# Row maxima negated on VectorE in place of GpSimd, with new slot numbers for all engines (graph network, one core)

## The chip, the cores and the metric

The program runs on one core of one Trainium2 chip. The metric is the device time of one execution in microseconds (us), as the median of several runs.

## What is computed

Four residual layers over x (16 graphs, 512 nodes, 64 features), each followed by a layer norm. The change touches only the second, a graph attention layer:

```python
def gat_layer(x, graph, W, b):
    h = x @ W
    s = jnp.einsum('bnd,bmd->bnm', h, h) * graph
    s = jnp.where(s == 0.0, NEG_INF, s)
    a = jax.nn.softmax(s, axis=2)
    return jnp.einsum('bnm,bmd->bnd', a, h) + b
heads = jax.vmap(lambda W, b: gat_layer(flow_x, graph, W, b))(Wh, bh)   # 8 heads of 128
...
out = gat_layer(x, graph, W_out, b_out)                                 # 1 head of 64
return jax.nn.leaky_relu(out, negative_slope=0.01)
```

The softmax subtracts each row's maximum. As ScalarE adds a bias in its exponential, what it needs is the negated maximum.

## The kernel before

Ahead of the attention layer stands layer 0 (to about 110 us), behind it layers 2 and 3 (from about 1030 us). Between them each engine runs the list of steps that `attention` writes out for it. The work comes in **pairs of heads** (a "unit" in the code, 8 per two graphs, 64 in all) and then 8 pairs of graphs of the output layer; each has four **tiles** of 128 query rows, so there are 288 tiles of two 128x512 score blocks. A hardware loop of 32 slots (two graphs, 8 pairs of heads) runs 7 times; the first two graphs and the output layer are written out.

A tile goes through these steps:

- TensorE `scores` (L1026 mask, L1036 products) into one of two bank pairs of PSUM
- VectorE `scale_max` (L784): multiplies the scores with the adjacency, writes E, and the row maximum to mx; two custom instructions, each with a small accumulator read behind it
- GpSimd `negate` (L458): negm = 0 - mx, 128x2
- ScalarE `exps` (L579): two exponentials with negm as bias, and the row sums
- VectorE `recip` (L795), 128x2
- GpSimd `norm` (L464): two multiplications of E by the reciprocal
- tiles 1 and 3 of a pair: TensorE `turn` (L1053) transposes into PSUM, ScalarE `probs_low` (L596) and VectorE `probs_high` (L803) copy out
- tile 0: ScalarE `high_0` (L588) and VectorE `low_0` (L764, 128x1024, both inputs in SBUF) split E into two halves of 16 bits; tile 2: GpSimd `halves_2` (L474, L477) does the same; `send` on SyncE (L313) transposes both by DMA

Once in a pair come TensorE `left` (L995 to L997), ScalarE `left_high` (L572) and VectorE `left_low` (L757) ahead of the scores; then TensorE `times_values` (L1071, L1080), ScalarE `u_high` (L601), VectorE `u_low` (L808), TensorE `head_out` (L1092), ScalarE `cat_small` (L608), VectorE `cat` (L815) and TensorE `add_h2` (L1102). Once in four pairs, with a new graph, GpSimd makes `double` and `values` (L444, L446, L452), SyncE transposes them (`turn_columns`, L304), and ScalarE `keep_high` (L615) and VectorE `keep_low` (L822) keep the sum.

The order of an engine's steps is set by the table LAG: a step of tile l (or of a pair, counted from its first tile) stands in slot l + int(LAG), and within a slot the steps are sorted by the fraction:

```python
first = s - int(LAG[name])
if first % every == 0 and low <= first < high:
    turns.append((LAG[name] % 1, n, len(turns), op, at, first // every))
```

So only the order on one and the same engine comes from the table; between engines there are semaphores. The buffers of a tile (E, mx, negm, rsum, rinv) are rings of 8.

Of the kernel before, what the change touches and what calls it, by code (L numbers as in the profile page):

```python
# [5 lines left out]
ALU = mybir.AluOpType  # L6
# [41 lines left out]

LAG = {

    "left": 1.8, "scores": 4.2, "turn": 7.8, "times_values": 12.65, "add_h2": 14.75,
    "head_out": 13.7, "rows": 12.15,

    "high_0": 8.95, "left_high": 2.55, "exps": 6.15, "probs_low": 8.3, "u_high": 13.25,
    "cat_small": 13.65, "keep_high": 16.3, "rows_sb": 11.8,

    "low_0": 9.0, "rows_low": 11.9, "left_low": 2.95, "recip": 6.75, "scale_max": 4.9, "probs_high": 8.7, "u_low": 13.45,
    "cat": 14.3, "keep_low": 18.7, "take_out": 14.15, "leaky": 15.9,

    "columns": 2.3, "send": 11.5,  # L60

    "halves_2": 8.1, "double": 0.05, "values": 4.9, "negate": 5.4, "norm": 7.25, "add_x": 19.45,
}
TAIL = 20
RING = 8
# [17 lines left out]
def loop(eng, first, end):  # L83

    with eng.Fori(first, end) as i:
        yield i


def build(nc, x, adj, net, wh, bh, w_out, b_out, w2, b2, w_self, w_nb, b3, out):
    with ExitStack() as ctx:  # L90
        def sb(name, shape, dt):
            return ctx.enter_context(nc.sbuf_tensor(name, shape, dt))
# [25 lines left out]
        zero = sb("zero", [P, 2], F32)  # L118
        mx = sb("mx", [P, RING, 2], F32)
        negm = sb("negm", [P, RING, 2], F32)  # L120
# [60 lines left out]
        S = {name: ctx.enter_context(nc.semaphore(name)) for name in SEMAPHORES.split()}  # L181

        def wait(eng, name, value):

            if isinstance(value, int) and value <= 0:
                return
            eng.wait_ge(S[name], value)
            if (eng is nc.gpsimd or eng is nc.sync) and not isinstance(value, int):
                eng.nop(nofuse=True)

        def wait_at_ends(eng, name, value):


            if isinstance(value, int):
                wait(eng, name, value)
# [18 lines left out]
        def slot(s, bodies):  # L214


            turns = []
            for n, (at, tile_ops, unit_ops, low, high) in enumerate(bodies):
                for ops, every in ((tile_ops, 1), (unit_ops, NB)):
                    for op, name in ops:  # L220
# [3 lines that stand above are left out]
            for *_, op, at, index in sorted(turns, key=lambda t: t[:3]):  # L224
                op(at, index)

        def attention(eng, tile_ops, head_ops, out_ops):


            far = 1 << 20  # L230
            for s in range(STEPS):
                slot(s, [(At("heads", 0), tile_ops, head_ops, 0, far)])
            for it in loop(eng, 1, B // 2):
                for s in range(STEPS):
                    slot(s, [(At("heads", it), tile_ops, head_ops, -far, far)])
            for s in range(NB * (B // 2) + TAIL):
                slot(s, [(At("heads", B // 2), tile_ops, head_ops, -far, 0),
                         (At("out", 0), tile_ops, out_ops, 0, NB * (B // 2))])
# [5 lines left out]
        def capped(value, most):  # L244
            return min(value, most) if isinstance(value, int) else value
# [124 lines left out]
        def _(pool):  # L370
# [23 lines left out]
            for e in (0, 1):  # L394
                r = HALF_ROWS[e]
# [55 lines left out]
                    wait(pool, "av_ps", at.ubase + u - 4)  # L451
                    pool.tensor_copy(XF[:, u // 4 % 2], of_graph(at, u)).then_inc(S["xf"], 1)  # L452

            def negate(at, l):
                r = l % RING
                wait_at_ends(pool, "s_exp", at.base + l - RING + 1)
                pool.wait_ge(S["s_max"], at.twice + 2 * l + 2)
                pool.tensor_tensor(negm[:, r, :], zero[:, :], mx[:, r, :], ALU.subtract).then_inc(S["s_neg"], 1)  # L458

            def norm(at, l):  # L460
                r = l % RING
                wait(pool, "s_rec", at.base + l + 1)
                for e in (0, 1):
                    last = pool.tensor_scalar(E[:, r, e, :], E[:, r, e, :], rinv[:, r, e:e + 1], P_SCALE,  # L464
                                              ALU.mult, ALU.mult)
                last.then_inc(S["s_norm"], 1)
# [14 lines left out]
            def add_x(at, u):  # L481
                pool.wait_ge(S["lr"], u + 1)
                pool.tensor_tensor(G2[:, :, P * u:P * u + P], LR, X[:, :, P * u:P * u + P], ALU.add)\
                    .then_inc(S["r1"], 1)

            attention(pool, [(norm, "norm"), (negate, "negate"), (halves_2, "halves_2")], [(double, "double"), (values, "values")],
                      [(add_x, "add_x")])

            whole_rows(1)
# [163 lines left out]
        def _(dve):  # L653
# [14 lines left out]
            for half in (0, 1):  # L668
                r = slice(F * half, F * half + F)
# [103 lines left out]
            def scale_max(at, l):  # L773
# [9 lines left out]
                for e in (0, 1):  # L783
                    dve.tensor_tensor_reduce(out=E[:, r, e, :], in0=scores_of(l)[e], in1=ADJX[:, l % NB, :],  # L784
                                             scale=1.0, scalar=-3.0e38, op0=ALU.mult, op1=ALU.max,
                                             accum_out=mx[:, r, e:e + 1]).then_inc(S["s_max"], 1)

            def recip(at, l):
                k = at.base + l
                r = l % RING  # L790
                wait_at_ends(dve, "s_norm", k - RING + 1)
                wait(dve, "s_exp", k + 1)
                ahead = int(-((LAG["scale_max"] - LAG["recip"]) // 1))
                wait(dve, "s_ps", capped(k + ahead + 1, UNIT_STEPS))
                dve.reciprocal(rinv[:, r, :], rsum[:, r, :]).then_inc(S["s_rec"], 1)  # L795
# [36 lines left out]
            def leaky(at, u):  # L832
# [2 lines left out]
                g = G2[:, :, P * u:P * u + P]  # L835
                dve.scalar_tensor_tensor(LR, g, SLOPE, g, ALU.mult, ALU.max).then_inc(S["lr"], 1)

            attention(dve, [(scale_max, "scale_max"), (recip, "recip"), (probs_high, "probs_high"), (low_0, "low_0")],
                      [(left_low, "left_low"), (u_low, "u_low"), (cat, "cat"),
                       (keep_low, "keep_low")],  # L840
                      [(left_low, "left_low"), (rows_low, "rows_low"), (take_out, "take_out"), (leaky, "leaky")])
# [319 lines left out]
```

## Time and profile before

| | |
|---|---|
| median of 3 runs | 1194.95 us (1193.62 to 1195.28) |
| the profiled execution | 1193.24 us, its span 1191.4 us |
| mean granted TensorE clock | 0.975 |
| PE (TensorE matmul) | 1058.0 us busy, 89% of the span |
| DVE (VectorE) | 933.9 us, 78% |
| POOL (GpSimd) | 885.9 us, 74% |
| ACT (ScalarE) | 811.3 us, 68% |
| DMA, hardware queue | 86.16 MB, 35.7% of 16 engines |

Busy is the time in which an engine executes something, as a share of the span; the shares are means over stages with different limits. Matmuls are pipelined, so a busy TensorE is not one at its peak. On VectorE and ScalarE the record of one instruction often overlaps the next by some 0.08 us, so that what a step costs is read from start to start.

### The profile page before, as it was taken

The numbers are of one execution on the slowest core, as the hardware profiler recorded it, in microseconds if no ns is written. First come the engines' busy times: TensorE is split into PE (matmuls) and PEld (weight loads), VectorE is DVE, ScalarE is ACT, GpSimd is POOL, SyncE is SP. The second block draws the span as 40 slices with busy tenths as digits, with TensorE's granted clock in tenths as the row PEclk, the third lists the DMA queues.
The fourth block names the chain that finished last, engine by engine and source line by source line (L and its number), as shares of the span: only waits on it lengthen the run. The fifth ranks groups of instructions, "written<-read, shape, count | busy, mean of one in ns | idle before, by whom it ended". The sixth has DMA issues, their size and how long they took to land.

```text
span 1191.4 us, 30733 instructions
## 1 busy us (share of the span) xinstructions
PE 1058.0 (89%) x10360; PEld 581.1 (49%) x10360; DVE 933.9 (78%) x2205; ACT 811.3 (68%) x1810; POOL 885.9 (74%) x1251
## 2 busy tenths in 40 slices
PE   6996899998999899898899989989999988789994
PEld 5552444454444454454454544544445555576471
DVE  6156788987888888788888889878888888474757
ACT  4343688887888788787877878878888877332131
POOL 2034888888888888788888888888888888633525
PEclk9998899999999999999999999999999999899997
DMA  6000434446335444334434443453354533100003
GB/s 146 1 1 15 100 82 92 97 81 104 85 81 98 90 96 92 81 80 104 85 80 101 78 99 90 87 100 82 87 99 75 90 81 81 36 1 1 1 1 70
DMA packets 343620, 87.87 MB, mean 74 GB/s; under 512 B 341968, under 2 KB 342992, under 8 KB 343504
## 3 DMA queue, kind: packets, MB, share of 16 engines
q1 hardware_dynamic: 343504, 86.16, 35.7%
q8 instruction: 92, 1.51, 0.6%
q14 instruction: 24, 0.20, 0.1%
HBM read 4.33 MB, written 2.10 MB: 5 GB/s over the span
## 4 chain that ended last, share of the span: by engine, by line
PE 32%; POOL 18%; DVE 17%; issue 17%; ACT 14%; DMA 1%; DVEq 0%; POOLq 0%; ACTq 0%; SPq 0%
POOL arena L464 9%; ACT arena L579 8%; PE PS L1071 6%; PE PS L951 5%; PE PS L1036 5%; DVE arena L784 4%; PE PS L932 4%; PE PS L1080 4%; PE PS L1026 3%; PE PS L1053 3%; DVE arena L803 2%; ACT arena L601 2%; POOL arena L477 2%; POOL negm L458 2%; PE PS L1102 2%
## 5 line engine op out<-in xcount | busy, mean ns | idle before, releaser
L464 POOL TENSOR_SCALAR arena<-arena,rinv 128x512 f32<-128x512 f32 x576 | 418.1, 726 | 88.0 <-DVE rinv L795 46.3
L579 ACT ACTIVATE arena<-arena,negm 128x512 f32<-128x512 f32 x576 | 409.4, 714 | 61.9 <-POOL negm L458 59.0
L784 DVE CUSTOM_DVE_ANT_0 arena<-PS,ADJX 128x512 f32<-128x512 f32 x576 | 370.7, 681 | 4.3 <-PE PS L1036 3.2
L1036 PE MATMUL PS<-arena 64*128 64x512 f16 x1728 | 238.2, 380 | 0.0
L1026 PE MATMUL PS<-MASK,IM 64*128 64x512 bf16 x1152 | 176.1, 382 | 38.5 <-DVE mx L784 28.5
L477 POOL TENSOR_TENSOR arena<-arena 128x512 f16<-128x512 f32 x144 | 163.7, 1157 | 9.4
L1071 PE MATMUL PS<-arena 128*64 128x256 f32 x1152 | 149.5, 404 | 11.7 <-issue 7.4
L1036 PEld LDWEIGHTS PS<-arena 64*128 64x128 f16 x1728 | 89.4, 95 | 99.8 <-issue 3.6
L608 ACT ACTIVATE arena<-PS,bhS 128x512 f32<-128x512 f32 x128 | 80.9, 683 | 75.1 <-PE PS L1092 75.1
L458 POOL TENSOR_TENSOR negm<-zero,mx 128x2 f32<-128x2 f32 x288 | 101.5, 352 | 33.7 <-DVE mx L784 10.8
L1053 PEld LDWEIGHTS PS<-ident,arena 64*128 64x128 f32 x2304 | 83.9, 138 | 83.8 <-issue 83.8
L1071 PEld LDWEIGHTS PS<-arena 128*64 128x64 f32 x1152 | 81.9, 143 | 75.7 <-issue 47.3
L1053 PE MATMUL PS<-ident,arena 64*128 64x64 f32 x2304 | 102.7, 229 | 12.9 <-POOL arena L464 12.8
L764 DVE TENSOR_TENSOR arena<-arena 128x1024 f16<-128x1024 f32 x72 | 109.9, 1526 | 1.2 <-ACT arena L588 0.8
L579 ACT ACTIVATION_READ_ACCUMULATOR arena<-arena,negm 128x1 f32 x576 | 110.0, 191 | 0.0
L795 DVE RECIPROCAL rinv<-rsum 128x2 f32<-128x2 f32 x288 | 46.4, 161 | 79.0 <-ACT arena L579 42.9
L1080 PE MATMUL PS<-arena 128*64 128x256 f16 x1728 | 108.0, 274 | 0.0
L803 DVE COPY arena<-PS 128x512 f32<-128x512 f32 x144 | 98.0, 681 | 9.4 <-PE PS L1053 9.4
L1080 PEld LDWEIGHTS PS<-arena 128*64 128x64 f16 x1728 | 97.3, 111 | 13.0 <-issue 1.6
L951 PE MATMUL PS<-arena,ATh 128*128 128x512 f16 x320 | 95.2, 379 | 3.3 <-ACT arena L560 1.2
L1026 PEld LDWEIGHTS PS<-MASK,IM 64*128 64x128 bf16 x1152 | 43.9, 96 | 96.7 <-DVE mx L784 65.1
L815 DVE SCALAR_TENSOR_TENSOR arena<-PS,bhP,arena 128x512 f32<-128x512 f32 x128 | 89.9, 744 | 0.0
(129 smaller groups left out, 1520.0 us busy)
## 6 DMA issues: line engine op xcount, KB each, us to landing
arena<-arena SPq DMA_TRANSPOSE x320, 2.7
X<-in_x_dram SPq DMA_DIRECT2D x8, 256.0 KB, 5.0
out_dram<-X SPq DMA_DIRECT2D x3, 512.0 KB, 3.8
arena<-in_adj_dram SPq DMA_DIRECT2D x1, 1024.0 KB, 5.6
arena<-in_L_gnn_Wh_dram SPq DMA_DIRECT2D x2, 256.0 KB, 3.7
out_dram<-X SPq DMA_DIRECT2D x2, 256.0 KB, 2.6
arena<-in_L_gnn_W_out_dram SPq DMA_DIRECT2D x1, 256.0 KB, 3.6
arena<-in_L_gnn_weight_dram SPq DMA_DIRECT2D x2, 80.0 KB, 3.5
```

The lines of the kernel that those rows point to most:

```text
L458: pool.tensor_tensor(negm[:, r, :], zero[:, :], mx[:, r, :], ALU.subtract).then_inc(S["s_neg"], 1)
L464: last = pool.tensor_scalar(E[:, r, e, :], E[:, r, e, :], rinv[:, r, e:e + 1], P_SCALE, ALU.mult, ALU.mult)
L477: last = pool.tensor_tensor(P16[:, u % 2, 1, 1, e, :], E[:, r, e, :], P16[:, u % 2, 1, 0, e, :], ALU.subtract)
L579: last = act.activation(E[:, r, e, :], E[:, r, e, :], ACT.Exp, bias=negm[:, r, e:e + 1], accum_out=rsum[:, r, e:e + 1])
L784: dve.tensor_tensor_reduce(out=E[:, r, e, :], in0=scores_of(l)[e], in1=ADJX[:, l % NB, :], scale=1.0, scalar=-3.0e38, op0=ALU.mult, op1=AL ...
L803: dve.tensor_copy(probs(u, i, 1), turned(1)).then_inc(S["p_high"], 1)
L951: last = pe.matmul(PS[:, c, :], left[:, j, bass.ds(P * i, P)], right[:, q, j, halfc(c)], start=(k == 0), stop=(k == 3 * NB - 1))
L1026: pe.matmul(bS[e], IM[r, F - F * h:F - F * h + P], MASK[r, i, h, :], start=(h == 0), stop=False, tile_position=(F * e, 0))
L1036: last = pe.matmul(bS[e], left_part[r, u % 2, block], right, start=False, stop=(way == 2), tile_position=(F * e, 0))
L1053: last = pe.transpose(turned(h)[:, j, e, :], E[rows, r, e, P * j:P * j + P], ident[rows, rows], tile_position=(F * h, 0))
L1071: pe.matmul(columns[HALF_ROWS[e], 1], v, PT[:, u % 2, e, j], start=(j == 0), stop=(j == NB - 1), tile_position=(0, F * e))
L1080: last = pe.matmul(columns[HALF_ROWS[e], 0], v, PT16[:, u % 2, part_p, e, j], start=(j == 0 and way == 0), stop=(j == NB - 1 and way == 2) ...
```

## The change

`negate` moves from the GpSimd list to VectorE's and becomes a TENSOR_SCALAR by -1.0; every number of LAG but those of scale_max and double differs. Cut to what matters:

```diff
 LAG = {
-    "left": 1.8, "scores": 4.2, "turn": 7.8, "times_values": 12.65, "add_h2": 14.75,
+    "left": 1.45, "scores": 3.9, "turn": 7.6, "times_values": 11.9, "add_h2": 15.35,
...
-    "halves_2": 8.1, "double": 0.05, "values": 4.9, "negate": 5.4, "norm": 7.25, "add_x": 19.45,
+    "halves_2": 8.65, "double": 0.05, "values": 0.05, "negate": 5.3, "norm": 8.2, "add_x": 19.85,
...
-            def negate(at, l):
-                r = l % RING
-                wait_at_ends(pool, "s_exp", at.base + l - RING + 1)
-                pool.wait_ge(S["s_max"], at.twice + 2 * l + 2)
-                pool.tensor_tensor(negm[:, r, :], zero[:, :], mx[:, r, :], ALU.subtract).then_inc(S["s_neg"], 1)
...
-            attention(pool, [(norm, "norm"), (negate, "negate"), (halves_2, "halves_2")], [(double, "double"), (values, "values")],
+            attention(pool, [(norm, "norm"), (halves_2, "halves_2")], [(double, "double"), (values, "values")],
...
+            def negate(at, l):
+                r = l % RING
+                wait_at_ends(dve, "s_exp", at.base + l - RING + 1)
+                wait(dve, "s_max", at.twice + 2 * l + 2)
+                dve.tensor_scalar(negm[:, r, :], mx[:, r, :], -1.0, None, ALU.mult).then_inc(S["s_neg"], 1)
...
-            attention(dve, [(scale_max, "scale_max"), (recip, "recip"), (probs_high, "probs_high"), (low_0, "low_0")],
+            attention(dve, [(scale_max, "scale_max"), (negate, "negate"), (recip, "recip"), (probs_high, "probs_high"), (low_0, "low_0")],
```

Lines behind the removed function move up by six: L784 of before is L778 of the change, L764 is L758, L464 is L458, L474 is L468, L588 is L582; from L795 on the numbers are the same again.

VectorE, around the end of a pair of heads; before: the maxima (L784, each with its accumulator read), low_0, u_low, the copy of transposed probabilities, the next reciprocal.

```order
L784 ISA mx 128x1
L764 TENSOR_TENSOR arena<-arena 128x1024
L808 TENSOR_TENSOR arena<-PS,arena 128x512
L803 COPY arena<-PS 128x4x2x64
L795 RECIPROCAL rinv<-rsum 128x2
```

And with the change, from the tile before on:

```order
L786 TENSOR_SCALAR negm<-mx 128x2
L795 RECIPROCAL rinv<-rsum 128x2
L778 ISA arena,mx<-PS,ADJX 128x512
L778 ISA mx 128x1
L778 ISA arena,mx<-PS,ADJX 128x512
L778 ISA mx 128x1
L758 TENSOR_TENSOR arena<-arena 128x1024
L786 TENSOR_SCALAR negm<-mx 128x2
L808 TENSOR_TENSOR arena<-PS,arena 128x512
L803 COPY arena<-PS 128x4x2x64
L795 RECIPROCAL rinv<-rsum 128x2
```

The negation of a pair's first tile stands behind low_0 and ahead of u_low; the other three of a pair stand behind cat (L815), behind left_low (L751) and, the first row here, directly behind the maxima.

ScalarE in the same part of a pair (L601/L595 is u_high, L596/L590 probs_low, L608/L602 cat_small, L579/L573 the exponentials), before:

```order
L601 ACTIVATE arena<-PS 128x512
L187 REGISTER_ALU
L596 ACTIVATE arena<-PS 128x4x2x64
L608 ACTIVATE arena<-PS,bhS 128x512 x2
L187 REGISTER_ALU
L579 ACTIVATE arena,rsum<-arena,negm 128x512 x2
```

and with the change:

```order
L595 ACTIVATE arena<-PS 128x512
L187 REGISTER_ALU
L590 ACTIVATE arena<-PS 128x4x2x64
L187 REGISTER_ALU
L573 ACTIVATE arena,rsum<-arena,negm 128x512 x2
L602 ACTIVATE arena<-PS,bhS 128x512 x2
```

cat_small has moved behind the next tile's exponentials. On GpSimd the negations are gone and halves_2 follows directly on norm of the same tile; on TensorE add_h2 has moved behind the next group of scores, and the edge of the hardware loop, which stood ahead of the scores of a pair's first tile, stands behind times_values.

## Rows read from the trace of the kernel before

**Rows 1.** Windows, 100 us: PE, PEld, DVE, ACT, POOL busy; PE clock, DMA share, GB/s
```profile
450.00:550.00 100.00, 91.73 (x995) 47.78 (x990) 84.75 (x215) 79.92 (x184) 85.70 (x125) 0.98 0.42 88
```

**Rows 2.** Waits, 300 to 800 us: total us, times, longest us
```profile
ACT arena L579 <- POOL negm L458: 29.0, 45, 2.0
DVE rinv L795 <- ACT arena L579: 27.0, 55, 0.6
```

**Rows 3.** Timeline of VectorE, one pair: start us, us, instruction, [idle before, releaser]
```profile
499.11 0.69 DVE L808 TENSOR_TENSOR arena<-PS,arena 128x512 f16<-128x512 f32 x1 [2.42 <-ACT arena L601]
...
500.32 0.15 DVE L795 RECIPROCAL rinv<-rsum 128x2 f32<-128x2 f32 x1
...
501.60 1.40 DVE L815 SCALAR_TENSOR_TENSOR arena<-PS,bhP,arena 128x512 f32<-128x512 f32 x2
503.64 0.17 DVE L795 RECIPROCAL rinv<-rsum 128x2 f32<-128x2 f32 x1 [0.64 <-ACT arena L579]
...
507.42 0.17 DVE L795 RECIPROCAL rinv<-rsum 128x2 f32<-128x2 f32 x1
507.51 0.68 DVE L784 CUSTOM_DVE_ANT_0 arena<-PS,ADJX 128x512 f32<-128x512 f32 x1
...
508.72 1.67 DVE L764 TENSOR_TENSOR arena<-arena 128x1024 f16<-128x1024 f32 x1
510.87 0.69 DVE L808 TENSOR_TENSOR arena<-PS,arena 128x512 f16<-128x512 f32 x1 [0.47 <-ACT arena L601]
```

**Rows 4.** Timeline of VectorE, L808 at the ends of pairs three, four, seven, eight
```profile
535.03 0.69 DVE L808 TENSOR_TENSOR arena<-PS,arena 128x512 f16<-128x512 f32 x1
...
548.59 0.69 DVE L808 TENSOR_TENSOR arena<-PS,arena 128x512 f16<-128x512 f32 x1 [2.12 <-ACT arena L601]
...
584.40 0.69 DVE L808 TENSOR_TENSOR arena<-PS,arena 128x512 f16<-128x512 f32 x1 [0.20 <-ACT arena L601]
...
601.03 0.69 DVE L808 TENSOR_TENSOR arena<-PS,arena 128x512 f16<-128x512 f32 x1 [2.64 <-ACT arena L601]
```

**Rows 5.** Timelines of TensorE and ScalarE: stops in a pair, at a graph's end, at the loop's edge
```profile
501.73 0.61 PE L1026 MATMUL PS<-MASK,IM 64*128 64x512 bf16 x4 [0.28 <-DVE mx L784]
...
546.55 0.72 ACT L579 ACTIVATE arena<-arena,negm 128x512 f32<-128x512 f32 x1 [2.01 <-POOL negm L458]
...
594.23 0.61 PE L1026 MATMUL PS<-MASK,IM 64*128 64x512 bf16 x4 [2.49 <-issue]
```

**Rows 6.** Timelines of VectorE and GpSimd in the last layer norm: small operations beside GpSimd
```profile
1175.42 0.17 DVE L709 TENSOR_SCALAR arena<-arena 128x8 f32<-128x8 f32 x1
1175.62 0.74 DVE L711 TENSOR_TENSOR arena<-arena 128x512 f32<-128x512 f32 x1
...
1177.72 1.01 DVE L719 TENSOR_SCALAR arena<-arena 128x16 f32<-128x16 f32 x1
...
1180.57 1.89 DVE L709 TENSOR_SCALAR arena<-arena 128x8 f32<-128x8 f32 x1
...
1176.81 1.90 POOL L424 TENSOR_TENSOR X<-arena 128x1024 f32<-128x1024 f32 x1
...
1180.54 1.90 POOL L424 TENSOR_TENSOR X<-arena 128x1024 f32<-128x1024 f32 x1
```

**Rows 7.** Timeline of GpSimd in head pairs: norm, halves_2, negate
```profile
503.98 1.46 POOL L464 TENSOR_SCALAR arena<-arena,rinv 128x512 f32<-128x512 f32 x2 [1.60 <-DVE rinv L795]
...
508.63 2.33 POOL L464 TENSOR_SCALAR arena<-arena,rinv 128x512 f32<-128x512 f32 x2
...
511.18 1.04 POOL L474 CAST arena<-arena 128x1024 f16<-128x1024 f32 x1
512.36 2.28 POOL L477 TENSOR_TENSOR arena<-arena 128x512 f16<-128x512 f32 x2
...
532.06 0.19 POOL L458 TENSOR_TENSOR negm<-zero,mx 128x2 f32<-128x2 f32 x1
532.35 1.47 POOL L464 TENSOR_SCALAR arena<-arena,rinv 128x512 f32<-128x512 f32 x2
```

More of the change, by code:

```diff
@@ L49 @@
 LAG = {
-    "left": 1.8, "scores": 4.2, "turn": 7.8, "times_values": 12.65, "add_h2": 14.75,
[L52 to L60, printed above, removed]
-    "halves_2": 8.1, "double": 0.05, "values": 4.9, "negate": 5.4, "norm": 7.25, "add_x": 19.45,
+    "left": 1.45, "scores": 3.9, "turn": 7.6, "times_values": 11.9, "add_h2": 15.35,
+    "head_out": 13.15, "rows": 11.0,
+    "high_0": 8.7, "left_high": 2.65, "exps": 5.75, "probs_low": 8.15, "u_high": 12.9,
+    "cat_small": 13.9, "keep_high": 16.9, "rows_sb": 11.2,
+    "low_0": 8.9, "rows_low": 12.25, "left_low": 3.25, "recip": 6.85, "scale_max": 4.9, "probs_high": 8.8, "u_low": 13.35,
+    "cat": 13.95, "keep_low": 17.3, "take_out": 14.75, "leaky": 18.4,
+    "columns": 0.15, "send": 8.75,
+    "halves_2": 8.65, "double": 0.05, "values": 0.05, "negate": 5.3, "norm": 8.2, "add_x": 19.85,
 }
```

## The prediction

> **What bounds the kernel now.** I read the windows first. In the stretch of head pairs no engine stands out: TensorE is busy 92 us of 100, GpSimd 86, VectorE 85, ScalarE 80, and the granted clock is 0.98 [rows 1]. A few tenths of a microsecond moved from one engine to another can therefore decide, and the question is what closes the cycle of one pair of heads. The waits say who stands still: ScalarE's exponentials wait for GpSimd's negation (29.0 us in 500), and VectorE waits 27.0 us for exponentials before the reciprocals [rows 2]. In the timeline of VectorE, L808 stands once in every pair, so the distance between two of them is the length of a pair: 11.76 us for the one shown, 35.92 for this and the next two together (499.11 to 535.03), 13.56 for the fourth and 16.63 for the eighth [rows 3, 4]. The eight pairs make a round of the hardware loop, of which seven look alike, so I take 11.97 (a third of 35.92) for six pairs in eight; the fourth carries a graph's new values, the eighth the edge of the hardware loop.
>
> In the 11.76 us pair VectorE stands idle for 0.64 and 0.47 us [rows 3], a few hundredths apart from that; its own work there is 10.65 us, with 1.67 us for L764. TensorE too is nearly closed: from 501.73, where the scores start as soon as VectorE gives the bank back, to the next L808 at 510.87 lie 9.14 us [rows 3, 5]; from L808 to that point VectorE needs 2.62 us of its own work (499.11 to 501.73). Sum 11.76. That ring holds whatever becomes of the negation.
>
> **The port.** Two engines can block each other here. In the last stage VectorE's L709, a TENSOR_SCALAR of 128x8 f32, takes 0.17 us with GpSimd out of the way (and 0.20 us to the instruction behind it that waits for it), but 1.89 us when it starts 0.03 us behind a GpSimd L424 of 1.90 us; another of 128x16 starts at 1177.72 and ends with the L424 that ends at 1178.71 [rows 6]. The small one waits until GpSimd's instruction is over. The other way round: L764 starts at 508.72 while the first of two L464 runs (508.63, unblocked 0.69, since two take 1.46 with 0.08 between them), ends at 510.39, and the two L464 take 2.33 us in place of 1.46 [rows 3, 7]. So whoever comes second waits for the whole instruction of the other, and 510.96 less 0.69 says that GpSimd's second L464 started at 510.27, 0.12 us ahead of the recorded end of L764: GpSimd was in line and got it.
>
> **What the change does.** The two tables move few instructions. On VectorE the old steps keep their order (only keep_low, once in four pairs, goes ahead of cat), and four negations per pair are put in: behind low_0, behind cat, behind left_low, and one directly behind the maxima. On TensorE add_h2 goes behind one more group of scores; on ScalarE cat_small goes behind the next exponentials. On SyncE the sends keep their order around the graph's transposes.
>
> GpSimd: each negation leaves it with 0.29 us from start to start (532.06 to 532.35 [rows 7]), so 1.2 us in a pair of 12, and its stops at the port go too. GpSimd then has room, and of that room nothing is gained as long as another engine closes the pair.
>
> ScalarE: it waits no longer for GpSimd. By the ring above this pays nothing in the short pairs. In a graph's fourth pair GpSimd makes the new values first and ScalarE waits 2.01 us for the negation [rows 5]; this goes away. cat_small behind exps fills a stop of ScalarE ahead of L608 and frees the exponentials on which the 0.64 us hangs.
>
> TensorE: add_h2 later takes a wait for cat off the path ahead of the transposes, but the next scores wait for the same cat, so I price it at nothing.
>
> VectorE: a negation that waits for nothing costs 0.09 us from start to start, taken from the reciprocal of the same shape (507.42 to 507.51 [rows 3]); the one directly behind the maxima waits for its own engine, 0.20 us by L709 [rows 6]. The four together: 0.47 us. The Trainium skill (VectorE: DVE Perf Modes, The DRAIN you can't avoid) says that a semaphore between two operations of the engine costs nothing extra; by that the fourth would cost 0.09 too and the sum over 72 pairs would be 8 us lower. The rows differ from it, 0.20 against 0.09, and I go by the rows.
>
> Now the port. I lay the steps out from the reciprocal ahead of low_0, time 0. VectorE: maxima to 1.30 (507.42 to 508.72 [rows 3]), low_0 wants the port at 1.30. GpSimd starts the two L464 0.34 us behind a reciprocal it waited for (503.64 to 503.98 [rows 3, 7]): 0.34 to 1.03, 1.11 to 1.80. So low_0 gets the port at 1.80 and ends 1.07 later (509.32 to 510.39 is what it took behind such an L464), at 2.87. GpSimd's halves_2 now follows norm directly, so its 1.04 us CAST [rows 7] is in line and runs from 2.75 to 3.79. The negation behind low_0 comes second and ends at about 3.82: **0.95 us**. Then u_low, the copy and the next reciprocal (1.21 us, 499.11 to 500.32), maxima and cat (2.68 us, 500.32 to 503.00 [rows 3]): the second negation asks at 7.7; GpSimd has done its two TENSOR_TENSOR and is in the second L464 of the next tile until 7.82: 0.2 us. The third asks 1.9 us behind its reciprocal, when the two L464 have ended 0.1 us ago: 0.1. The fourth asks 1.30 us behind its reciprocal, in the middle of the second L464 that ends at 1.80: 0.55 us with its own cost. Together 1.8 us, against 0.47 without the port.
>
> VectorE's pair is then 10.65 - 0.1 (low_0 waits a little less) + 1.8 = 12.35 us, longer than the ring of 11.76: VectorE closes it, and both its idle stops are eaten. Against 11.97 that is +0.38, six times in eight: +2.3 us. The fourth pair is 13.56 us with a stop of 2.12 ahead of its L808 [rows 4]: 11.44 of work and the negations make 13.2, so I take -0.3 for this pair and -0.3 for the eighth, whose 2.49 us of stop is TensorE's own at the loop's edge [rows 5]. A round gains 1.7 us, eight rounds 13.5; the eight pairs of the output layer, which negate as well, 3. The profiled execution took 1193.2 (span 1191.4, 1.8 around it); the median of the runs is 1.7 above it. Median plus 16.5: **1211 us**.
>
> The bounds of the unknown: a negation costs at least 0.09 us and at most a whole GpSimd instruction (0.69 to 1.16 us); all four at the least gives the first rival, all four in the middle of one the last.
>
> **Rivals.**
>
> Faster, the port does not count: the smallest instruction seen waiting is 128x8, here it is 128x2. If it passes, VectorE's pair is 10.55 + 0.47 = 11.0, and the ring of 11.76 closes it. Six pairs gain 0.21 each, the fourth about 1.3 of its 2.01, the eighth 1.2: 3.8 us a round, 30 in all: 1165. Against it speaks that nothing in rows 6 depends on the size: 128x16 and 128x8 wait alike. The Trainium skill (VectorE: DVE Perf Modes, What auto-detection actually checks) lets an operation with one source use both ports if source and destination lie in SBUF and their outermost dimensions are even, whatever their length; two is even, so by that rule this negation waits as well. No row of before has one so short. Chance 0.22.
>
> Faster by less: the small one slips in at the end of low_0, ahead of the CAST. Then 0.85 us of the 1.8 fall away, VectorE's pair is 11.5, and the ring closes it again; the others still cost where the edges are: 2.4 a round, 1176. Against it speaks the L464 at 510.27. Chance 0.12.
>
> No change: VectorE's stops and the negations weigh each other up (a pair of 12.0 with the fourth and eighth as they were): 1193 to 1197. Chance 0.08.
>
> Worse: the second and third negation too fall into the middle of an instruction (0.35 us more each, if GpSimd runs half an instruction later than laid out). The pair is then 12.9 to 13.0, 5 us a round: 1241. It decides as soon as GpSimd's L464 are not done 1.8 us behind their reciprocal. Chance 0.08.
>
> **How the numbers follow.** The forecast has 0.50. A measurement of this kernel can tell about 0.2% from no change, 2.4 us. Faster: 0.22 + 0.12 = 0.34. Same: 0.08. Slower: 0.50 + 0.08 = 0.58. The range goes from 1168 (leaves out about half of the first rival) to 1230 (the forecast with its third negation late, leaves out the worst case).
>
> **What would show it.** Right: VectorE's TENSOR_SCALAR negm with a minimum near 0.17 us and a mean near 0.5 us, one in four of them about a microsecond long and ending with GpSimd's CAST; VectorE at 90% or more of a pair, its stops ahead of L808 nearly gone; L808 to L808 12.3 to 12.4 us; GpSimd below 80%; no wait of ScalarE for negm in the fourth pair. Wrong: a mean of negm near 0.17 us, or VectorE still with half a microsecond of stops in each pair, or pairs of 11.8 us.

## The result and the profile after

| | median us | ratio to before, 95% interval |
|---|---|---|
| before | 1194.26 (20 runs) | |
| after the change | 1198.27 (20 runs) | 1.003 [1.0022, 1.0038] |

The change makes the kernel slower by 4.0 us, which is clear of the noise. The forecast had the sign and the wait at the port right, but it said 16.5 us, four times too much.

The page of the profile after, its groups of instructions (busy us, mean ns of one, idle before and its releaser), beside the windows of the same 100 us as [rows 1]:

```profile
L458 POOL TENSOR_SCALAR arena<-arena,rinv 128x512 f32<-128x512 f32 x576 | 409.9, 712 | 168.0 <-DVE rinv L795 135.4
L468 POOL CAST arena<-arena 128x1024 f16<-128x1024 f32 x72 | 124.2, 1725 | 9.4
L786 DVE TENSOR_SCALAR negm<-mx 128x2 f32<-128x2 f32 x288 | 120.1, 417 | 12.0 <-issue 8.5
```

```profile
450.00:550.00 100.00, 90.81 (x987) 47.94 (x989) 94.17 (x246) 80.30 (x182) 79.51 (x93) 0.98 0.48 88
```

VectorE has gone from 84.8 to 94.2 us of 100, GpSimd from 85.7 to 79.5. The negation takes 417 ns in the mean, where one that waits for nothing takes 150. The two other rows show where GpSimd's freed time has gone: it waits 135.4 us for reciprocals of VectorE (46.3 before), and the CAST, 1.03 us in every one of its 72 records before, takes 1.73 in the mean.

A pair of heads on VectorE's timeline after (the first row answers to [rows 3], the L808 rows to [rows 4]):

```profile
524.65 0.99 DVE L786 TENSOR_SCALAR negm<-mx 128x2 f32<-128x2 f32 x1
525.68 0.69 DVE L808 TENSOR_TENSOR arena<-PS,arena 128x512 f16<-128x512 f32 x1
...
529.63 0.16 DVE L786 TENSOR_SCALAR negm<-mx 128x2 f32<-128x2 f32 x1
...
531.59 0.16 DVE L786 TENSOR_SCALAR negm<-mx 128x2 f32<-128x2 f32 x1
...
533.65 0.40 DVE L786 TENSOR_SCALAR negm<-mx 128x2 f32<-128x2 f32 x1
...
535.24 1.56 DVE L758 TENSOR_TENSOR arena<-arena 128x1024 f16<-128x1024 f32 x1
536.73 1.00 DVE L786 TENSOR_SCALAR negm<-mx 128x2 f32<-128x2 f32 x1
```

and GpSimd's in the same pair:

```profile
523.79 1.83 POOL L468 CAST arena<-arena 128x1024 f16<-128x1024 f32 x1
...
532.58 1.46 POOL L458 TENSOR_SCALAR arena<-arena,rinv 128x512 f32<-128x512 f32 x2 [1.09 <-DVE rinv L795]
534.28 1.46 POOL L458 TENSOR_SCALAR arena<-arena,rinv 128x512 f32<-128x512 f32 x2 [0.25 <-DVE rinv L795]
535.87 1.83 POOL L468 CAST arena<-arena 128x1024 f16<-128x1024 f32 x1
```

The negation behind low_0 starts at 524.65 and ends at 525.64; the CAST ends at 525.62. The one directly behind the maxima starts at 533.65, beside a GpSimd L458 pair (532.58 to 534.04), and ends at 534.05; the other two take 0.16. The order of the waits is what the forecast had laid out, with one long, one middling and two short; their sizes are compared further down. The L808 of this round:

```profile
411.47 0.68 DVE L808 TENSOR_TENSOR arena<-PS,arena 128x512 f16<-128x512 f32 x1
...
513.55 0.68 DVE L808 TENSOR_TENSOR arena<-PS,arena 128x512 f16<-128x512 f32 x1
...
538.24 0.68 DVE L808 TENSOR_TENSOR arena<-PS,arena 128x512 f16<-128x512 f32 x1
549.72 0.69 DVE L808 TENSOR_TENSOR arena<-PS,arena 128x512 f16<-128x512 f32 x1 [0.67 <-ACT arena L595]
...
562.66 0.69 DVE L808 TENSOR_TENSOR arena<-PS,arena 128x512 f16<-128x512 f32 x1
```

The pairs are 12.13 (513.55 to 525.68), 12.56 (with keep_low in it, 0.6 us that before stood in the pair behind), 11.48 (in it GpSimd makes the new graph's values, from 541.74 on) and 12.94 us. Of the stops ahead of L808 one in a round is left, 0.67 us here. In four of the eight pairs of a round VectorE stands idle for less than 0.12 us in all: there it closes the pair. The pair of 11.48 us escapes the long wait: its negation behind low_0 takes 0.15 us, as GpSimd, later by the graph's values, starts the CAST only at 549.66. A whole round of eight pairs is 102.08 us (411.47 to 513.55) against 101.92 for the one in [rows 3, 4] (499.11 to 601.03). Over six rounds each the means are 102.1 and 101.2. The last L808 of the heads stands 4.2 us later than before (928.78 against 924.57).

### The profile page after: what moved, and what is told of

Its sections match the earlier page's. It is cut to its first block, busy times and chain, and to the rows that moved or that the text cites. A ratio compares the mean times of both kernels' runs of the same rounds, so it can differ in the third digit from the quotient of the medians.

```text
span 1194.8 us, 30726 instructions
## 1 busy us (share of the span) xinstructions
PE 1058.4 (89%) x10360; PEld 584.1 (49%) x10360; DVE 1021.2 (85%) x2493; ACT 817.2 (68%) x1810; POOL 831.6 (70%) x963
## 4 chain that ended last, share of the span: by engine, by line
PE 35%; DVE 21%; issue 16%; POOL 15%; ACT 12%; DMA 1%; DVEq 1%; POOLq 0%; SPq 0%; ACTq 0%
ACT arena L573 7%; DVE arena L778 6%; POOL arena L458 6%; PE PS L1036 5%; PE PS L951 5%; PE PS L1071 5%; PE PS L932 4%; PE PS L1026 4%; PE PS L1053 4%; PE PS L1080 3%; POOL arena L471 3%; POOL arena L468 3%; PE PS L1102 2%; DVE negm L786 2%; DVE arena L815 2%
## 5 line engine op out<-in xcount | busy, mean ns | idle before, releaser
L458 POOL TENSOR_SCALAR arena<-arena,rinv 128x512 f32<-128x512 f32 x576 | 409.9, 712 | 168.0 <-DVE rinv L795 135.4
L573 ACT ACTIVATE arena<-arena,negm 128x512 f32<-128x512 f32 x576 | 409.4, 713 | 56.9 <-DVE negm L786 51.2
L778 DVE CUSTOM_DVE_ANT_0 arena<-PS,ADJX 128x512 f32<-128x512 f32 x576 | 369.2, 677 | 3.3 <-PE PS L1036 2.4
L1036 PE MATMUL PS<-arena 64*128 64x512 f16 x1728 | 242.0, 382 | 0.0
L1026 PE MATMUL PS<-MASK,IM 64*128 64x512 bf16 x1152 | 180.6, 385 | 25.1 <-DVE mx L778 22.4
L1071 PE MATMUL PS<-arena 128*64 128x256 f32 x1152 | 142.2, 389 | 10.2 <-issue 8.1
L1036 PEld LDWEIGHTS PS<-arena 64*128 64x128 f16 x1728 | 91.9, 95 | 99.4 <-issue 5.1
L1053 PEld LDWEIGHTS PS<-ident,arena 64*128 64x128 f32 x2304 | 87.8, 140 | 90.3 <-issue 89.2
L468 POOL CAST arena<-arena 128x1024 f16<-128x1024 f32 x72 | 124.2, 1725 | 9.4
L786 DVE TENSOR_SCALAR negm<-mx 128x2 f32<-128x2 f32 x288 | 120.1, 417 | 12.0 <-issue 8.5
L1071 PEld LDWEIGHTS PS<-arena 128*64 128x64 f32 x1152 | 78.7, 138 | 71.3 <-issue 41.7
L758 DVE TENSOR_TENSOR arena<-arena 128x1024 f16<-128x1024 f32 x72 | 108.7, 1510 | 1.2 <-ACT arena L582 1.2
L573 ACT ACTIVATION_READ_ACCUMULATOR arena<-arena,negm 128x1 f32 x576 | 108.2, 188 | 0.0
L590 ACT ACTIVATE arena<-PS 128x512 f32<-128x512 f32 x144 | 84.6, 588 | 33.8 <-PE PS L1053 29.9
L815 DVE SCALAR_TENSOR_TENSOR arena<-PS,bhP,arena 128x512 f32<-128x512 f32 x128 | 90.0, 744 | 3.8 <-ACT arena L602 2.0
```

The lines of the kernel that those rows point to most:

```text
L468: pool.tensor_copy(P16[:, u % 2, 1, 0], E[:, r]).then_inc(S["b2_hi"], 1)
L573: last = act.activation(E[:, r, e, :], E[:, r, e, :], ACT.Exp, bias=negm[:, r, e:e + 1], accum_out=rsum[:, r, e:e + 1])
L786: dve.tensor_scalar(negm[:, r, :], mx[:, r, :], -1.0, None, ALU.mult).then_inc(S["s_neg"], 1)
L1026: pe.matmul(bS[e], IM[r, F - F * h:F - F * h + P], MASK[r, i, h, :], start=(h == 0), stop=False, tile_position=(F * e, 0))
L1036: last = pe.matmul(bS[e], left_part[r, u % 2, block], right, start=False, stop=(way == 2), tile_position=(F * e, 0))
L1053: last = pe.transpose(turned(h)[:, j, e, :], E[rows, r, e, P * j:P * j + P], ident[rows, rows], tile_position=(F * h, 0))
```

## The experiments

All ratios are to the kernel before on the same chip and in the same rounds. The kernels of the table ran on three chips, so two of them are compared by these ratios and not by their medians.

| kernel | slot numbers | negation | median us | ratio [95% interval] |
|---|---|---|---|---|
| move_only | before | VectorE, TENSOR_SCALAR | 1203.94 | 1.0105 [1.009, 1.0119] |
| layout_only | changed | GpSimd | 1202.4 | 1.0086 [1.0073, 1.0099] |
| no_port | changed | VectorE, TENSOR_REDUCE | 1194.31 | 1.003 [1.0021, 1.0039] |
| early | changed, negate 4.9 | VectorE, TENSOR_SCALAR | 1207.09 | 1.0126 [1.0111, 1.014] |
| control | changed | VectorE, TENSOR_SCALAR | 1198.29 | 1.0049 [1.0033, 1.0065] |
| addh2_old | changed, add_h2 14.5 | VectorE, TENSOR_SCALAR | 1206.36 | 1.0122 [1.0103, 1.0141] |
| np_addh2 | changed, add_h2 14.5 | VectorE, TENSOR_REDUCE | 1183.2 | 0.9923 [0.9903, 0.9943] |
| np_halves | changed, halves_2 9.5 | VectorE, TENSOR_REDUCE | 1177.03 | 0.9876 [0.9857, 0.9896] |
| no_port_old | before | VectorE, TENSOR_REDUCE | 1176.12 | 0.9873 [0.9854, 0.9892] |
| ts_halves | changed, halves_2 9.5 | VectorE, TENSOR_SCALAR | 1177.29 | 0.9891 [0.9868, 0.9914] |
| act_old | before | ScalarE | 1195.73 | 1.003 [1.0016, 1.0044] |
| np_graph | changed, three numbers | VectorE, TENSOR_REDUCE | 1173.73 | 0.9846 [0.9827, 0.9865] |

### The two halves of the change: move_only and layout_only

move_only is the kernel before with `negate` out of GpSimd's list and in VectorE's, as in the change, and no number altered; its four negations come to stand in the same places. layout_only is the change with the old `negate` back on GpSimd:

```diff
-    "halves_2": 8.65, "double": 0.05, "values": 0.05, "negate": 5.3, "norm": 8.2, "add_x": 19.85,
+    "halves_2": 8.65, "double": 0.05, "values": 0.05, "negate": 6.3, "norm": 8.2, "add_x": 19.85,
```

> The slot numbers of before, the negation on VectorE in the very places of the change (behind low_0, cat, left_low, and directly behind the maxima). Theory P (the port closes VectorE's pair, and the new numbers only repair ScalarE's order): negm behind low_0 again about 1.0 us, pairs 12.4 to 12.6 us, time 1202 to 1210. Rival L (the new numbers do nothing, the move is all): the time of the change, 1196 to 1200. Rival M (the move itself gains, the new numbers lose): below 1192.

> The new slot numbers, the negation still on GpSimd in its old place of that queue (behind norm of two tiles earlier, number 6.3). Theory P: GpSimd stays nearly full, but ScalarE's stop ahead of cat_small is filled, so at or a little below before: 1186 to 1195, pairs 11.7 to 12.0. Rival L: within 2.4 us of before. Rival M: above 1200.

The move alone costs 12.5 us, the new numbers alone 10.2 us, both together 3.6 to 5.8 (its own measurement and the control). Neither half is good, and they are no sum: the new numbers are worth 7 to 9 us to the moved negation and cost 10 us without it. Theory P had the first half right. It was wrong on layout_only, and so was L; only M had that one on its side, and M was wrong on move_only. In layout_only ScalarE waits 54.9 us of 500 for GpSimd's negation (29.0 in [rows 2]); which of the new numbers does this was not taken apart. The trace of move_only shows two L808 in a short pair, and between them the negations and the one stop:

```profile
526.72 0.68 DVE L808 TENSOR_TENSOR arena<-PS,arena 128x512 f16<-128x512 f32 x1
...
530.52 0.27 DVE L786 TENSOR_SCALAR negm<-mx 128x2 f32<-128x2 f32 x1
...
531.20 0.17 DVE L795 RECIPROCAL rinv<-rsum 128x2 f32<-128x2 f32 x1 [0.41 <-ACT arena L573]
...
533.10 0.16 DVE L786 TENSOR_SCALAR negm<-mx 128x2 f32<-128x2 f32 x1
...
535.16 0.41 DVE L786 TENSOR_SCALAR negm<-mx 128x2 f32<-128x2 f32 x1
...
538.26 1.00 DVE L786 TENSOR_SCALAR negm<-mx 128x2 f32<-128x2 f32 x1
539.17 0.68 DVE L808 TENSOR_TENSOR arena<-PS,arena 128x512 f16<-128x512 f32 x1
```

That is 12.45 us, of which 0.41 is a stop for exponentials. The forecast said 12.35 us of work and no stop, so VectorE's own work, 12.0 us, came out 0.3 us below it, and the nearness of the two lengths is luck.

### The port by itself: no_port and no_port_old

One line is altered, in the change (no_port) and in move_only (no_port_old). It takes the maximum over a single element and flips its sign, which gives the same value in the same place:

```diff
-                dve.tensor_scalar(negm[:, r, :], mx[:, r, :], -1.0, None, ALU.mult).then_inc(S["s_neg"], 1)
+                dve.tensor_reduce(negm[:, r, :], mx[:, r, :].unsqueeze(2), AX, ALU.max, negate=True).then_inc(S["s_neg"], 1)
```

> The change with only the form of the negation altered: TENSOR_REDUCE by maximum over one element with negation in place of TENSOR_SCALAR, same place, same value. The reductions of the layer norms (L700, L711) ran beside GpSimd without being lengthened. Theory P: mean of negm 0.17 us, CAST back at 1.03 us, VectorE's pair 11.1 us of work, the ring of 11.76 closes the pair again: 1165 to 1180, stops ahead of L808 come back. Rival L (what costs is four more instructions with their waits on VectorE, not the port): no faster than 1194.

> The kernel move_only (slot numbers of before, negation on VectorE) with TENSOR_REDUCE in place of TENSOR_SCALAR: it completes the square of form and slot numbers. Theory W (on the path the waits at the port cost what VectorE's pair is longer than the next ring): pairs of 11.8 to 12.0 with the graph pairs shorter, 1176 to 1188, so 16 to 28 us less than move_only, while with the new slot numbers the same edit gave 4. Rival N (the form is worth 4 us with either set of numbers, the rest is the numbers'): 1197 to 1202.

Duration of all 288 negations (min/median/max, ns), with the new numbers in the change and in no_port, and with the old numbers in move_only and in no_port_old:

```profile
L786 DVE TENSOR_SCALAR negm<-mx x288: 150/265/1000, 109.0 to 1018.3; 128x2 f32<-128x2 f32 x144
L786 DVE TENSOR_REDUCE negm<-mx x288: 140/144/157, 108.9 to 1013.1; 128x2 f32<-128x2 f32 x144
```
```profile
L786 DVE TENSOR_SCALAR negm<-mx x288: 152/312/1035, 109.0 to 1027.0; 128x2 f32<-128x2 f32 x144
L786 DVE TENSOR_REDUCE negm<-mx x288: 139/145/157, 109.0 to 999.3; 128x2 f32<-128x2 f32 x144
```

Not one of 288 reductions was held up in either kernel, beside the same GpSimd instructions. This shows that the waits are those of the form, not of the place. The Trainium skill (VectorE: DVE Perf Modes, the perf-mode tier table) lists tensor_reduce in the 1x mode alone, to which the same page gives one read port and one write port, and (SBUF — State Buffer, SBUF: two separate sides) describes the second port pair as a lock that one of the two engines holds for a whole instruction; the traces agree, with 1.00 us for the longest TENSOR_SCALAR of 128x2 in the change and 0.157 us for the longest TENSOR_REDUCE.

What it is worth differs: with the old numbers 1.0105 goes to 0.9873, 27.7 us, the largest step of all, and the move with this form beats the kernel before by 15 us. Its shortest pairs are 11.76 us, the length of the ring in the prediction, with VectorE's stops back. With the new numbers the ratio is 1.003, at most some 2 us below the change (1.003 and 1.0049); the 4 us that the expectation of no_port_old names is a difference of medians from different chips. Theory W is right, and P is refuted for no_port: the waits went, VectorE's stops came back, and a round is 101.2 us, only 0.9 less than in the change. Rival L had that time (no faster than 1194), but not its cause, as the same edit gains 27.7 us with the old numbers. Something else closes the pairs of no_port.

### The second ring: add_h2 and halves_2

The timelines of no_port, GpSimd first, then TensorE (its first row is from the turn before) and VectorE, show what:

```profile
520.83 1.84 POOL L468 CAST arena<-arena 128x1024 f16<-128x1024 f32 x1
522.82 2.28 POOL L471 TENSOR_TENSOR arena<-arena 128x512 f16<-128x512 f32 x2
525.19 1.46 POOL L458 TENSOR_SCALAR arena<-arena,rinv 128x512 f32<-128x512 f32 x2
```
```profile
514.88 0.71 PE L1053 MATMUL PS<-ident,arena 64*128 64x64 f32 x16 [1.13 <-POOL arena L458]
...
526.80 0.71 PE L1053 MATMUL PS<-ident,arena 64*128 64x64 f32 x16 [0.20 <-POOL arena L458]
527.32 0.62 PE L1026 MATMUL PS<-MASK,IM 64*128 64x512 bf16 x4
527.75 0.84 PE L1036 MATMUL PS<-arena 64*128 64x512 f16 x6
528.51 1.08 PE L1102 MATMUL PS<-arena,WO 128*64 128x512 f32 x4
529.53 0.61 PE L1026 MATMUL PS<-MASK,IM 64*128 64x512 bf16 x4
```
```profile
518.90 0.17 DVE L795 RECIPROCAL rinv<-rsum 128x2 f32<-128x2 f32 x1 [0.64 <-PE PS L1036]
...
520.19 1.58 DVE L758 TENSOR_TENSOR arena<-arena 128x1024 f16<-128x1024 f32 x1
...
532.11 1.59 DVE L758 TENSOR_TENSOR arena<-arena 128x1024 f16<-128x1024 f32 x1
```

low_0 (L758) asks at 520.19, has to wait for GpSimd's L458 and ends at 521.77; the CAST asks at 520.83 and ends at 522.67 in place of 521.87; the two TENSOR_TENSOR and norm of tile 3 follow without a gap until 526.65; the transposes of tile 3 start at 526.80, then its scores, add_h2, the next scores, their maxima, and low_0 again at 532.11. That ring is 11.92 us long, which is the length of four pairs in eight of no_port. The stops show that it closes: TensorE stands 1.13 and 0.20 us for GpSimd's norm ahead of the transposes, and VectorE 0.64 us for the scores ahead of the reciprocal at 518.90 (a tenth in the turn shown, in which VectorE is nearly full from L808 on). 1.02 us of the ring (528.51 to 529.53) is add_h2. In the kernel before, add_h2 stands ahead of those transposes, where TensorE of no_port waits. The forecast had priced this move at nothing. Four kernels test it:

```diff
-    "left": 1.45, "scores": 3.9, "turn": 7.6, "times_values": 11.9, "add_h2": 15.35,
+    "left": 1.45, "scores": 3.9, "turn": 7.6, "times_values": 11.9, "add_h2": 14.5,
```

for addh2_old (in the change) and np_addh2 (in no_port);

```diff
-    "halves_2": 8.65, "double": 0.05, "values": 0.05, "negate": 5.3, "norm": 8.2, "add_x": 19.85,
+    "halves_2": 9.5, "double": 0.05, "values": 0.05, "negate": 5.3, "norm": 8.2, "add_x": 19.85,
```

for ts_halves (in the change) and np_halves (in no_port). The control is the change, unaltered.

> The change itself, beside the other three on the same chip: 1.003 times before, as in its own measurement. In its pairs VectorE has no stops left, so VectorE closes them.

> The change with add_h2 at 14.5, its old place on TensorE (behind the scores of tile 2, ahead of the transposes of tile 3). Theory G (besides VectorE a second ring, low_0 - CAST - the two TENSOR_TENSOR - norm of tile 3 - transposes - scores - maxima - low_0, stands close behind it, and add_h2 lies inside that ring in the change and ahead of it before): the short pairs are VectorE's and stay, the graph pairs get up to 1.0 us shorter, so 1188 to 1196. Rival F (add_h2 in its old place fetches back the wait for cat): 1198 to 1206, as add_h2 then waits for VectorE, which runs later than before.

> The kernel no_port with add_h2 at 14.5. Theory G: with the waits at the port taken off VectorE, the ring through GpSimd closes the pairs of no_port (11.92); without add_h2 in it, it is up to 1.0 us shorter, so the ring of 11.76 or VectorE's 11.1 closes them: 1176 to 1188. Rival F: no gain over no_port, 1192 or more.

> The kernel no_port with halves_2 at 9.5: on GpSimd it stands behind norm of tile 3 instead of ahead of it. Theory G: norm of tile 3 and the transposes behind it no longer wait for 3.4 us of halves_2 nor for low_0, pairs 11.2 to 11.8, 1155 to 1180, unless the DMA of tile 2, 3 us later, becomes the last for times_values. Rival V (VectorE or TensorE alone set the pair): as no_port, 1190 to 1197.

> The change with halves_2 at 9.5 (behind norm of tile 3), the negation a TENSOR_SCALAR as in the change. Theory W: the negation behind low_0 no longer meets the CAST of 1.03 us but at most an L458 of 0.69, mean of negm 0.25 to 0.35 us, and the GpSimd ring is gone too: 1184 to 1194. Rival N (the port cost of a negation hangs on how busy GpSimd is, not on the place): mean of negm near 0.42 as in the change, 1196 or more.

With TENSOR_REDUCE add_h2's old place is worth 12.8 us (1.003 to 0.9923), as Theory G had it; that is most of the 18.7 us between no_port and no_port_old, and what the other 6 us belong to was not taken apart. With TENSOR_SCALAR the same edit costs 8.7 us (1.0049 to 1.0122), as Rival F had it, and G was wrong there. So the place of add_h2 has no price of its own: gain or loss depends on what else closes the pair. Where VectorE closes it, add_h2 in its old place waits for VectorE's cat (18.1 us of TensorE's weight loads in 500 us of addh2_old) and hands the delay on to scores for which VectorE then stands still:

```profile
PEld PS L1102 <- DVE arena L815: 18.1, 30, 0.8
PE PS L1092 <- DVE arena L808: 16.2, 30, 1.0
```
```profile
DVE rinv L795 <- PE PS L1036: 12.0, 38, 1.4
```

(waits of addh2_old, 300 to 800 us; the control has 7.0 us in 9 waits for the last.) A short pair shows both parts: 12.18 us in addh2_old against 11.95 in the change, of which 0.11 is more idle time (a stop of 0.17 for scores) and 0.12 a longer negation behind cat (0.27 in place of 0.16), which now meets GpSimd's norm. That these are what costs the 8.7 us is argued from such rows, not shown by a run.

halves_2 behind norm of tile 3 takes the CAST out of the way of low_0 and halves_2 out of the ring: 0.9876 and 0.9891, with either form, 18.8 us below the control with TENSOR_SCALAR. The CAST is back at 1.04 us in the median of np_halves, and short pairs are 11.5 and 12.0 us. Theory G's 1155 was too bold: TensorE then waits for the later DMA of tile 2 (10.9 us in 500), and the graph pairs are 13.3 us. In ts_halves the mean of the negation is 0.328 us, inside Theory W's 0.25 to 0.35, but the time is 7 us below W's range and the same as with TENSOR_REDUCE within the intervals: VectorE's waits at the port no longer decide.

np_graph takes up the graph pairs: "double" to 0.25 and "values" to 1.25, so that ScalarE's copy of tile 0 does not wait 2.85 us for them:

```profile
539.65 1.06 ACT L582 ACTIVATE arena<-arena 128x1024 f16<-128x1024 f32 x1 [2.85 <-POOL arena L458]
```

> The kernel np_halves with double at 0.25 and values at 1.25: in a graph pair GpSimd makes norm of tile 0 first and the new graph's values behind it, so that ScalarE's L582 does not wait for it (2.85 us at 539.65 in np_halves). Theory G: the graph pairs go from 13.3 to 12.0 or 12.5, 12 to 20 us less: 1158 to 1166. Rival: the transposes of the new graph land later and TensorE's left waits for them: 1177 or more.

One graph pair per round falls from 13.27 to 11.90 us; the other falls too, from 13.33 to 11.52, but the pair behind it becomes 13.25, and the pair behind the first, at the loop's edge, has a mean of 15.3 in place of 14.4. 1173.73 us lies between the two expectations. 0.9846 is the lowest ratio here, 18.4 us below the kernel before; its interval overlaps those of np_halves and no_port_old, so the gain of this last step (3.6 us by the ratios) is unclear.

### Two other places for the negation: early and act_old

early has "negate" at 4.9, which puts each negation directly behind its maxima. act_old removes it from GpSimd and gives it to ScalarE, ahead of each pair of exponentials, with the numbers of before:

```diff
+                act.activation(negm[:, r, :], mx[:, r, :], ACT.Copy, scale=-1.0).then_inc(S["s_neg"], 1)
```

> The change with negate at 4.9 in place of 5.3: all four negations stand directly behind the maxima, ahead of low_0, cat and left_low. Theory P: the one of the first tile meets the second L464 of GpSimd (0.4 us) in place of the CAST (1.0 us), all four are now of the kind that took 0.40; two wait 0.3 more than before, so 0.1 us per pair is left: 1188 to 1200. Rival L (own waits of VectorE are what costs): three more of them at 0.12 to 0.2 us, 72 times: 1220 or more.

> The kernel before with the negation on ScalarE (Copy with scale -1.0 of 128x2) directly ahead of each exponential, nothing on VectorE or GpSimd. ScalarE does not share the port and had 2 us of stops in a pair. If 0.22 us and a wait for its own engine (0.1 us) are what it costs, ScalarE goes to 11.2 us in a pair, below the ring of 11.76: 1170 to 1185. Rival: the own wait lies between the exponentials and u_high and lengthens the ring through ScalarE: 1195 or more.

early is the literal "right behind making them", and 9 us slower than the change (1.0126 against 1.003 and 1.0049). The negation of tile 0 now stands between the maxima and low_0:

```profile
517.26 0.39 DVE L786 TENSOR_SCALAR negm<-mx 128x2 f32<-128x2 f32 x1
517.55 1.21 DVE L758 TENSOR_TENSOR arena<-arena 128x1024 f16<-128x1024 f32 x1
```

It starts at 517.26, 0.12 us behind the accumulator read of the maxima (517.14), where low_0 starts in the change, and takes 0.39, as Theory P had it (0.4 against 1.0). low_0 no longer waits (1.21 us in the median, 1.56 in the change), so it ends 0.06 us later behind the maxima than it does there. Neither expectation of the time held. VectorE is not full: ahead of L808 it stands for ScalarE for 0.63 to 0.72 us in four pairs of eight. What closes the pairs of early no run shows.

In act_old a negation costs ScalarE 0.24 us (500.96 to 501.20 on its timeline), one microsecond a pair; VectorE waits 41.0 us for exponentials in place of 27.0 [rows 2], and the time is 1.003: the rival's side, though the ring through the reciprocals and not that through u_high is the one seen waiting.

## Why the forecast was wrong in its size

1. **The port.** Right in place, a little high in size. It forecast 0.95, 0.2, 0.1 and 0.55 us for the four negations, 1.8 together. In the pair that ends at 538.24 they cost 0.91 (536.73 to 537.64), 0.07, 0.06 and 0.43 from start to start, 1.47 together: the second starts 0.02 us behind the end of GpSimd's L458 (529.61), where the forecast had it just ahead. VectorE's work in the pairs of 11.95 and 12.13 us, which have all four waits and no keep_low, is 11.9 and 12.1 us, for 12.35 forecast. VectorE is busy for 94% of the time, as forecast; its stops are gone in four pairs of eight, not in all. no_port_old puts the price of all these waits at 27.7 us with the old numbers.
2. **The move.** As a change of its own (the numbers of before) it costs 12.5 us, and the short pairs are 12.45 us for 12.35 forecast, though with a stop in them.
3. **The new numbers: the step that failed.** "I price it at nothing", of add_h2 on TensorE. With TENSOR_SCALAR this one number is worth 8.7 us, enough to turn 1.0122 into 1.0049. With add_h2 in its old place the profiled execution has its last L808 at 938.30, 13.7 us later than before, where the forecast said 13.5 for the heads; with the change it is 4.2, and 5.9 in the control. That 13.7 meets 13.5 is in part luck: in addh2_old four pairs of a round lose 1.7 us (1.5 forecast), but the graph's pair and the next gain 1.2 and the two at the loop's edge lose 1.4, where next to nothing was forecast for either. The working had looked whether a wait is removed, and said that the next scores wait for the same cat. They do, but in the change they start 0.56 us behind the end of cat (529.72 to 530.28) and in addh2_old 1.6 us (533.76 to 535.37), because there the 1.0 us of add_h2 and the transposes stand between. It had not asked whose path the 1.0 us of add_h2 itself lies on. By the same omission the ring through GpSimd was not seen, which is what makes no_port gain next to nothing.
4. **The pairs.** Sums over a round, means of six. Four short pairs (the first, second, fifth and sixth behind 411.47) went from 48.2 to 49.1 us, +0.9 for +1.5 forecast, although keep_low, 0.6 us, came into two of them. The graph's pair and the next, for which +0.1 was taken (-0.3 and +0.38), went from 25.3 to 24.4, of which 0.6 is the keep_low that left them. The two at the loop's edge, for which +0.1 was taken as well, went from 27.7 to 28.5, although a keep_low left them too. In all a round grew by 0.9 us and not by 1.7, and the pairs outside these six rounds gained 1 us.
5. **The output layer.** Forecast +3 us, with no working. From the last L808 to the last L827 it is 110.9 us before, 108.4 with the change (to 1035.43 and 1037.20) and 110.0 in the control, the same kernel: it gained 0.9 to 2.5. Behind the last L827 the profiled executions differ by 1.6 us again (156.0 us before at a granted clock of 0.94, 157.6 us after at 0.92, TensorE busy for 131.3 and 133.7 us in the same 772 matmuls), in layers that the change does not touch: that difference goes with the clock. Why the clock was granted lower no run shows.

The first rival (no port) is refuted by the 417 ns, the second (the small one slips in ahead of the CAST) by the 0.83 to 1.03 us that the negation behind low_0 costs in seven pairs of eight. "No change" (1193 to 1197, a pair of 12.0, chance 0.08) came nearest: the short pairs without keep_low are 11.95 and 12.13, and the time is 1.3 us above its range. The mechanism of the last one (1241; its own terms, 5 us a round and 3, add up to 1238) occurs in part: the second negation takes 0.26 to 0.34 us in four pairs of eight, and the third 0.52 in the pair behind the graph's.

## What to carry to other kernels

When several engines are each nine tenths full, look for the rings (a chain of waits that comes back to its own step a period later) before pricing a step, and price it by the rings it lies on: the same microsecond of add_h2, put back in its old place, cost 9 us with one form of the negation and saved 13 us with the other. A table of slots tuned for one ring can hide what a cheaper instruction would bring; try the cheaper one with the old table too. And a tiny operation is not free because it is tiny: count who holds what it needs, and pick a form that needs less.

## What the runs showed of the hardware that was not expected

- A TENSOR_SCALAR of 128x2 f32 between SBUF tensors waits until GpSimd's running instruction is over, as low_0 of 128x1024 does: up to 1.00 us in the change and 1.13 us in early for two elements. TENSOR_REDUCE with negation makes the same numbers in 0.14 us, and never took more than 0.157 us in 576 records of two kernels.
- GpSimd, waiting, gets the port ahead of VectorE's next instruction. The CAST ends 0.02 us before the negation behind low_0 does, although that negation stands directly behind low_0.
- The fourth negation, directly behind its maxima, starts 0.12 us behind their accumulator read (533.53 to 533.65, and 0.12 us again in early), where the reciprocal in the same place before starts at once (507.42 to 507.42): the wait for its own engine has a price, as the forecast had taken from [rows 6].
- On ScalarE a negation of 128x2 costs 0.24 us from start to start, on GpSimd 0.29, on VectorE without the port 0.07 (529.63 to 529.70 in the trace after is the distance to the next reciprocal).
